# Layers 1 and 2 of a graph network read rows of h in place and scale them on load; every other group is transposed in 32x32 blocks

**Profile.** The page is one execution under the profiler, slowest core; times in us unless marked ns, Lnnn a source line. Parts: engine busy times, 40 slices in busy tenths (PEclk is TensorE's granted clock), DMA queues, the critical chain, the costliest instruction groups (busy, mean ns, idle before and its releaser), DMA issues.

```text
span 2446.6 us, 46059 instructions
## 1 busy us (share of the span) xinstructions
PE 2254.2 (92%) x12779; PEld 1639.0 (67%) x12779; DVE 1295.2 (53%) x4790; ACT 1261.2 (52%) x3025; POOL 1198.2 (49%) x1195
## 2 busy tenths in 40 slices
PE   6989979999998898999999899799999999978884
PEld 6989945555555885555555689566666666668873
DVE  5777733333332663333333267466666666669985
ACT  2344436666663444666666344233333333358884
POOL 6777567424223777723322477761114211257774
PEclk9999989999999999999999999899999999999998
DMA  7899948779776885877977687798888888866685
GB/s 242 280 351 329 350 159 286 270 261 315 260 265 233 239 247 187 288 266 267 310 260 255 225 250 238 185 257 223 224 223 237 234 217 225 225 201 217 204 282 177
DMA packets 556805, 609.36 MB, mean 249 GB/s; under 512 B 259851, under 2 KB 300014, under 8 KB 556554
## 3 DMA queue, kind: packets, MB, share of 16 engines
q1 hardware_dynamic: 518922, 534.31, 68.5%
q0 software_dynamic: 37632, 72.11, 10.3%
HBM read 328.73 MB, written 282.50 MB: 250 GB/s over the span
## 4 chain that ended last, share of the span: by engine, by line
PE 73%; issue 8%; POOL 7%; DVE 6%; DMA 3%; ACT 2%; SPq 1%; POOLq 0%; ACTq 0%; DVEq 0%
PE ps L1077 21%; PE ps L1083 21%; PE ps L1102 11%; PE ps L997 4%; POOL got L516 4%; PE ps L1066 4%; PE ps L1091 4%; PE ps L1022 3%; DVE ystat L909 2%; PE ps L1042 2%; DMA got<-h_rows,src_i 2%; PE ps L1013 1%; POOL hd L546 1%; PE ps L1047 1%; PE ps L1178 1%
## 5 line engine op out<-in xcount | busy, mean ns | idle before, releaser
L546 POOL DMA_INDIRECT hd<-z_rows,dst_i x294 | 293.6, 999 | 902.6 <-DMA z_rows<-z_new 815.8
L1077 PE MATMUL ps<-zT,w 128*128 128x512 f32 x1176 | 558.3, 597 | 12.0 <-DVE zT L818 8.9
L1083 PE MATMUL ps<-vT,w 128*128 128x512 f32 x1176 | 553.3, 593 | 0.0
L1243 ACT ACTIVATE vT<-ps,bn_bias,bn_scale 128x512 f32<-128x512 f32 x588 | 456.6, 777 | 58.6 <-PE ps L1077 20.0
L803 DVE COPY row<-ps 128x512 f32<-128x512 f32 x196 | 135.5, 691 | 607.9 <-PE ps L1091 581.8
L1077 PEld LDWEIGHTS ps<-zT,w 128*128 128x128 f32 x1176 | 224.7, 192 | 294.8 <-issue 276.9
L554 POOL DMA_INDIRECT z_rows<-hd,put_i x294 | 286.5, 974 | 105.5 <-issue 83.5
L997 PE MATMUL ps<-xg 128*128 128x128 f32 (+1 forms) x2352 | 317.5, 281 | 4.7 <-DMA xg<-h_rows 4.5
L997 PEld LDWEIGHTS ps<-xg 128*128 128x128 f32 (+1 forms) x2352 | 294.2, 197 | 5.5 <-DMA xg<-h_rows 5.5
L1083 PEld LDWEIGHTS ps<-vT,w 128*128 128x128 f32 x1176 | 200.7, 191 | 141.0 <-issue 141.0
L1261 ACT ACTIVATE hT<-ps,b_c 128x512 f32<-128x512 f32 x194 | 133.3, 687 | 261.3 <-PE ps L1083 261.3
(11 more groups left out here) (171 smaller groups left out, 3910.7 us busy)
## 6 DMA issues: line engine op xcount, KB each, us to landing
z_rows<-z_new SPq DMA_DIRECT2D x344, 256.0 KB
z<-z_rows SPq DMA_DIRECT2D x294, 256.0 KB, 3.6
h_cols<-hT SPq DMA_DIRECT2D x196, 256.0 KB, 2.6
h_rows<-row SPq DMA_DIRECT2D x196, 256.0 KB, 2.8
xg<-h_rows SPq DMA_DIRECT2D x196, 256.0 KB
got<-h_cols SPq DMA_DIRECT2D x98, 256.0 KB
ea<-h_cols SPq DMA_DIRECT2D x98, 256.0 KB
xg<-y_rows SPq DMA_DIRECT2D x98, 256.0 KB
```

Of the source, the lines that this page charges most:

```text
L546: pool.indirect_dma_start(hd[:, t, :], None, rows, bass.IndirectOffsetOnAxis(dst_i[:, t:t + 1], 0), bounds_check=rows.shape[0] - 1, oob_is ...
L1077: pe.matmul((psU0, psU1)[c][:, :], w1[:, c * D:(c + 1) * D], zT[n % 2][:, :], start=True, stop=True).then_inc(u_up, 1)
L1083: last = pe.matmul(psH[:, :], w2[:, c, :], vT[n % 2][:, c, :], start=c == 0, stop=c == 1)
L1243: act.activation(vT[n % 2][:, c, :], (psU0, psU1)[c][:, :], ACT.Relu, bias=bn_bias[:, c:c + 1], scale=bn_scale[:, c:c + 1]).then_inc(v_up, 1)
```

**Timings so far.**

| what | value |
|---|---|
| median of three runs | 2450.34 us |
| the profiled execution, its span | 2448.7 us, 2446.6 us |
| TensorE matmul busy | 2254.2 us (92%) |
| VectorE, ScalarE, GpSimd busy | 1295.2, 1261.2, 1198.2 us |
| share of the chain that ended last: PE, issue, POOL, DVE | 73%, 8%, 7%, 6% |
| chain, lines of up and down (L1077, L1083) | 21%, 21% |
| chain, transposes of z (L1066) and of h (L1091) | 4%, 4% |
| scaled copy of h, L805 (one) | 0.741 us |
| row put by GpSimd, L554 (98 per layer, one) | 0.974 us |
| DMA moved | 609.36 MB, mean 249 GB/s |

**Task.**

```python
# x: 50000 x 128, 12500 edges sorted by dst, edge_attr 12500 x 128, float32
h, h_list = x, [x]
for l in range(3):
    msg = relu(h[src] + edge_attr)
    agg = segment_sum(msg, dst, num_segments=n)
    z = (1.0 + eps[l]) * h + agg
    u = z @ W1[l] + b1[l]                       # 128 -> 256
    u = gamma[l] * (u - u.mean(0)) * rsqrt(u.var(0) + 1e-5) + beta[l]
    h = relu(relu(u) @ W2[l] + b2[l])           # 256 -> 128
    h_list.append(h)
x = layernorm(x + concatenate(h_list, 1) @ lin_w + lin_b)
g = x @ W.T
x = layernorm(x + segment_sum(g[src], dst, n) + g)
```

**Change tried.** The separate stores of h and of scaled h become one: the rows of h are stored once in the place that z is read from, and the puts of z go over rows of h. After layers 0 and 1 there is one scale per row in HBM, filled with 1 + eps of the next layer; after each layer's row puts, 98 more indirect puts write 1 for the destination rows. The scales are loaded in eight pieces during the group stage before they are used, in both layouts; VectorE multiplies each loaded z group by them in layers 1 and 2. The row puts of layers 1 and 2 wait for all gathers by source and all loads of h of the layer. In layers 0 and 1, odd groups (in the order of work) are loaded in 128-byte pieces and transposed by VectorE in 32x32 blocks; even groups keep the transpose by TensorE. Layer 2 keeps block transposes for all groups, after the scaling. The gathered destination rows are multiplied by 1 + eps when they are added.

```diff
...
+def by_blocks(n):
+    return n >= GROUPS * (LAYERS - 1) or n % 2 == 1
+def blocks_through(n):
+    return sum(by_blocks(m) for m in range(n + 1))
+def plain_through(n):
+    return n + 1 - blocks_through(n)
+def z_landed(n):
+    return sum(64 if by_blocks(m) else 16 for m in range(n % ZS, n + 1, ZS))
...
+PLACES = [0, 14, 28, 2 * (PAIRS - PAIR_0), 54, 68, 82, 96, GROUPS]
+PIECES = len(PLACES) - 1
+def piece_step(k):
+    return max(64 + 4 * k, PLACES[k + 1] + 2)
...
-    H = [None, rows_dram("h1_rows"), rows_dram("h2_rows")]
...
     Z = rows_dram("z_rows")
+    H = [None, Z, Z]
...
+    U = [None] + [nc.dram_tensor(f"scale{l}", [GROUPS * GROUP, 1], F32).ap() for l in (1, 2)]
...
-            def store_z(l, g):
-                k = g % 2
-                sp.wait_ge(z_new_up, l * GROUPS + g + 1)
-                sp.dma_start(Z[ORDER[g]].rearrange("p (r d) -> p r d", r=R), z_new[k][:, :, :]).then_inc(z_stored[k], 16)
+            def fill_scales():
+                sp.wait_ge(scale_up, 2)
+                sp.dma_start(U[1].rearrange("(p n) o -> p (n o)", p=P), scale_r[:, :, :].rearrange("p g r -> p (g r)")).then_inc(scale_fill, 16)
+                sp.dma_start(U[2].rearrange("(p n) o -> p (n o)", p=P),
+                             scale_b[:, :, :].rearrange("p g j -> p (g j)")[:, 0:GROUPS * R]).then_inc(scale_fill, 16)
+            def load_scales(l, k):
+                lo, hi = ORDER[PLACES[k]], ORDER[PLACES[k + 1] - 1] + 1
+                if k == 0:
+                    sp.wait_ge(scale_put, 16 * TILES * l)
+                if l > 1:
+                    sp.wait_ge(z_scaled, GROUPS * (l - 2) + PLACES[k + 1])
+                with nc.allow_non_contiguous_dma("a scale for each row"):
+                    for b in range(4):
+                        sp.dma_start(scale_b[32 * b:32 * (b + 1), lo:hi, :],
+                                     U[l].rearrange("(g c j) o -> c g (j o)", c=32, j=16)[:, lo:hi, :]).then_inc(scale_in, 16)
+                    sp.dma_start(scale_r[:, lo:hi, :],
+                                 U[l].rearrange("(g p r) o -> p g (r o)", p=P, r=R)[:, lo:hi, :]).then_inc(scale_in, 16)
...
                         plain(sp)
-                if l == LAYERS - 1:
-                    if g >= ZS:
-                        sp.wait_ge(block_T, g - ZS + 1)
-                    else:
-                        sp.wait_ge(z_T, n - ZS + 1)
+                if n >= ZS:
+                    sp.wait_ge(z_T, plain_through(n - ZS))
+                    sp.wait_ge(block_T, blocks_through(n - ZS))
+                if by_blocks(n):
...
                 else:
-                    if n >= ZS:
-                        sp.wait_ge(z_T, n - ZS + 1)
...
                             store_h(l, i - 3)
-                            store_z(l + 1, i - 3)
+                        for k in range(PIECES):
+                            if i == piece_step(k):
+                                load_scales(l + 1, k)
...
+            def put_scales(l):
+                pool.wait_ge(scale_fill, 32)
+                for t in range(TILES):
+                    pool.indirect_dma_start(U[l], bass.IndirectOffsetOnAxis(put_i[:, t:t + 1], 0), ones[:, 0:1], None,
+                                            bounds_check=NODES - 1, oob_is_err=False).then_inc(scale_put, 16)
...
+                    for q in range(XS):
+                        pool.wait_ge(x_in[q], 16 * len(range(q, (l + 1) * GROUPS, XS)))
+                    for k in range(RING):
+                        pool.wait_ge(src_in[k], 16 * sum(SIZES[m % NSC] for m in range(k, (l + 1) * NSC, RING)))
                     for k in range(2):
-                        pool.wait_ge(z_stored[k], 16 * PAIRS * l)
+                        pool.wait_ge(dst_in[k], 8 * TILES * (l + 1))
...
                     put_rows(l, c)
+                if l < LAYERS - 1:
+                    put_scales(l + 1)
...
             for k in range(2):
-                pool.wait_ge(z_stored[k], 16 * PAIRS * LAYERS)
+                pool.wait_ge(z_stored[k], 16 * PAIRS)
...
                 dve.wait_ge(dst_in[c % 2], 16 * CT * (l * (CHUNKS // 2) + dst_rank(l, c) + 1))
-                if l == 0:
-                    dve.scalar_tensor_tensor(hd[:, t, :], hd[:, t, :], self_w[:, 0:1], tot[n % TS][:, :], ALU.mult, ALU.add).then_inc(z_row_up, 1)
-                else:
-                    dve.tensor_tensor(hd[:, t, :], hd[:, t, :], tot[n % TS][:, :], ALU.add).then_inc(z_row_up, 1)
+                dve.scalar_tensor_tensor(hd[:, t, :], hd[:, t, :], self_w[:, l:l + 1], tot[n % TS][:, :], ALU.mult, ALU.add).then_inc(z_row_up, 1)
...
+            def scale_z(n):
+                l, g = divmod(n, GROUPS)
+                if g == 0:
+                    dve.wait_ge(scale_in, 80 * PIECES * l)
+                dve.wait_ge(z_in[n % ZS], z_landed(n))
+                if by_blocks(n):
+                    rows, scale = z[n % ZS][:, :].rearrange("p (j a) -> p j a", a=32), scale_b[:, ORDER[g], :]
+                else:
+                    rows, scale = z[n % ZS][:, :].rearrange("p (r d) -> p r d", d=D), scale_r[:, ORDER[g], :]
+                dve.tensor_tensor(rows, rows, scale.unsqueeze(2).to_broadcast(list(rows.shape)), ALU.mult).then_inc(z_scaled, 1)
+            def transpose_blocks(n):
+                dve.wait_ge(z_in[n % ZS], z_landed(n))
+                if n >= GROUPS:
+                    dve.wait_ge(z_scaled, n - GROUPS + 1)
+                dve.wait_ge(u_up, 2 * max(n - 1, 0))
+                dve.transpose(zT[n % 2][:, :].rearrange("p (l c h) -> p h l c", l=4, c=32), z[n % ZS][:, :]).then_inc(block_T, 1)
...
                 dve.tensor_copy(row[k][:, :, :], psR[:, :].rearrange("p (r d) -> p r d", d=D)).then_inc(row_up, 1)
-                dve.wait_ge(z_stored[k], 16 * (PAIRS * l + g // 2))
-                dve.tensor_scalar(z_new[k][:, :, :], psR[:, :].rearrange("p (r d) -> p r d", d=D), self_w[:, l + 1:l + 2], None,
-                                  ALU.mult).then_inc(z_new_up, 1)
...
                         order_tables()
+                        start_scales()
...
                 if l < LAYERS - 1:
+                    n = l * GROUPS
+                    for g in range(4):
+                        if l:
+                            scale_z(n + g)
+                        if by_blocks(n + g):
+                            transpose_blocks(n + g)
                     for g in range(GROUPS):
+                        if l and g + 4 < GROUPS:
+                            scale_z(n + g + 4)
                         copy_h(l, g)
+                        if g + 4 < GROUPS and by_blocks(n + g + 4):
+                            transpose_blocks(n + g + 4)
...
                     for g in range(4):
-                        transpose_blocks(g)
+                        scale_z(l * GROUPS + g)
+                        transpose_blocks(l * GROUPS + g)
...
                         if i + 4 < GROUPS:
-                            transpose_blocks(i + 4)
+                            scale_z(l * GROUPS + i + 4)
...
                             y_add(i)
+                        if i + 4 < GROUPS:
+                            transpose_blocks(l * GROUPS + i + 4)
...
                 q = n % ZS
-                pe.wait_ge(z_in[q], 16 * (n // ZS + 1))
-                pe.wait_ge(zT_up, n)
+                pe.wait_ge(z_in[q], z_landed(n))
+                if n >= GROUPS:
+                    pe.wait_ge(z_scaled, n - GROUPS + 1)
+                pe.wait_ge(zT_up, plain_through(n) - 1)
...
             def up(n):
-                if n < GROUPS * (LAYERS - 1):
-                    pe.wait_ge(zT_up, n + 1)
-                else:
-                    pe.wait_ge(block_T, n - GROUPS * (LAYERS - 1) + 1)
+                if by_blocks(n):
+                    pe.wait_ge(block_T, blocks_through(n))
+                else:
+                    pe.wait_ge(zT_up, plain_through(n))
...
                 n = l * GROUPS
-                if l < LAYERS - 1:
+                if not by_blocks(n):
...
                         up(n + i)
-                    if l < LAYERS - 1 and i + 1 < GROUPS:
+                    if i + 1 < GROUPS and not by_blocks(n + i + 1):
```

More of the change, by code:

```diff
@@ L212, in gnn_kernel @@
         z_new = bufs("z_new", [P, R, D])
+        scale_b = sb("scale_b", [P, GROUPS, 16])
+        scale_r = sb("scale_r", [P, GROUPS, R])
         got_x2 = got + ea
@@ L257, in gnn_kernel @@
         bn_step = sem("bn_step"); bn_var_up = sem("bn_var_up"); bn_std_up = sem("bn_std_up"); bn_up = sem("bn_up")
-        z_in = sems("z_in", ZS); z_T = sem("z_T"); block_T = sem("block_T"); zT_up = sem("zT_up"); u_up = sem("u_up"); v_up = sem("v_up")
+        z_in = sems("z_in", ZS); z_T = sem("z_T"); block_T = sem("block_T"); z_scaled = sem("z_scaled"); scale_up = sem("scale_up"); scale_fill = sem("scale_fill"); scale_put = sem("scale_put"); scale_in = sem("scale_in"); zT_up = sem("zT_up"); u_up = sem("u_up"); v_up = sem("v_up")
```

(31 more changed lines are left out.)

**Estimate beforehand.** The prediction took the matrix engine as the limit in the group stages of layers 0 and 1, and summed 2450 - 42 (transposes) + 12 (later puts) + 4 (stage starts) = 2424 us, range 2404 to 2448.

**Outcome.** Change in run time: +0.26%.

The changed kernel took 2456.19 us (median of 19 runs, 2449.27 to 2464.96) beside 2450.39 us for the kernel before (19 runs, 2444.89 to 2454.41): ratio 1.0026, interval 1.0015 to 1.0038. It is slower by some 4 to 9 us where 26 us less were forecast (2424 us, range 2404 to 2448). The profiled execution took 2450.1 us, with a span of 2448.3 us, near the low end of the kernel's own runs.

The account below looks back on a forecast made before the run.

Parts of the forecast that it names:

- The gain of the transposes: Group stages of layers 0 and 1: TensorE's transpose of z, about 0.43 us, leaves every other group, 42 us less.
- relief of the queues: DMA queues: dropping 196 stores of 256 KB relieves them; 128-byte loads and small scale packets take back part; no us given.
- The later puts: Before group stages of layers 1 and 2: puts over h wait for every gather of sources, some 6 us each, 12 us.
- The start of the stages: Start of group stages: scaling before the first transpose under 1 us each, four block-load issues some 2 us; about 4 us.
- The scale puts: 98 puts hold GpSimd at least 95 us in a 422 us stage, ahead of gathers that wait anyway; no us added.
- The strongest way to the other side: Scale and block loads hold up the in-order load queue, z late, matrix engine idles 0.5 us+ a group: 2470 us; slower 0.09.

**Why the prediction was wrong.**

**The main cause.** Four-byte writes of the new scale table, falling close together in HBM, and the traffic that then met in the same part of the stage took back about three quarters of the gain (32.9 of 43.0 us, 19.8 us of it by the closeness alone); the longer stretches between the group stages, mostly from later puts of z, took more than the rest (13.7 us). Without any scale table in HBM (the scales set once in SBUF, without the scale 1 of the destination rows, all else as changed) the kernel took 2419.7 us, 0.9870 of the kernel before (0.9853 to 0.9886); with the table it took 2456.19 us, 1.0026 (1.0015 to 1.0038). From the profiles, in us:

| what | group stages 0 and 1 | between the stages |
|---|---|---|
| blocks and rows in place, no table: 419.7 to 397.6 and 419.5 to 398.6 | -43.0 | |
| scale loads, no scale puts: to 398.5 and 399.2 | +1.5 | |
| scale puts, 512 bytes apart: to 403.8 and 405.5 | +11.6 | |
| the same puts into the dense table, 4 bytes a row: to 414.5 and 414.6 | +19.8 | |
| row puts wait for all loads and gathers, and a stage starts with a scaling: 181.4 to 187.4 and 180.5 to 188.2 | | +13.7 |

That is +3.6 us; group stage 2 and the two ends of the program give back 2.0 us, and the spans differ by 1.7 us (2448.3 and 2446.6 us). The medians differ by 5.8 us. The profiled run was one of the faster ones, and the rest is not accounted for. The stages and stretches are of one profiled run of each kernel.

**The gain of the transposes, 42 us: right.** The prediction took TensorE's transpose of z, 0.43 us, from every other group. Without the table the two stages came down by 43.0 us. The trace of the changed kernel shows groups of 4.31 us and of 3.87 us in turn until the scale puts begin. The gain came only where the second store of h was dropped, which the prediction named only as relief of the queues. With the blocks put alone into the kernel before, stores of h and of scaled h both kept, the kernel took 2461.2 us, ratio 1.0044 (1.0029 to 1.0059): DMA share 0.91 where it was 0.83, and VectorE waiting 77.9 us in 140 us for a buffer of h.

**The later puts, 12 us: right in size by luck, and the wait was misnamed.** The prediction let the first put wait for the gathers by source, and took the last of them to land a little before the last message was added, at 925.17 us, which gave some 6 us a stage. In the trace of the kernel before, that gather had landed at 920.39 us, only 1.6 us after the first put. The last load of h for the Gram matrix landed at 924.45 us, 5.6 us after it, and the new rule waits for those loads as well; the sum did not name them. In the changed kernel the last gather landed at 916.33 us and the last load of h at 920.05 us, and the first put went out at 921.06 us. With only these waits added to the kernel before, the two stretches between the stages grew by 11.9 us in sum, and it took 2462.43 us, ratio 1.0059 (1.0038 to 1.0080).

**The start of the stages, 4 us: too high.** The prediction added under 1 us a stage for the first scaling and some 2 us for the four issues of a block load. From the issue of the 14th put to the first matmul up the time grew by 0.8 us in layer 1 (6.9 to 7.7) and by 0.7 us in layer 2 (8.1 to 8.8), which is about one scaling on VectorE (0.67 us in the mean). The four issues of a block load did not show. Group stage 2 was 3.8 us shorter, which was not foreseen and whose cause is open.

**The scale puts: the step that failed.** The prediction charged the 98 puts with GpSimd's time alone, at least 95 us of it, and called that hidden; the scales' small packets were to "take back part" of the relief of the queues, without a price. At the first scale puts GpSimd's time was indeed not the cost. What cost was that other transfers slowed as soon as the first scale put had gone out (445.42 us). In the 32 us from 448 us on, 139 GB/s were moved and a 2 KB packet took 194 ns in the mean; 59 of 1762 such packets took over 1 us. With the same puts to addresses 512 bytes apart, 197 GB/s were moved in the same stretch, a 2 KB packet took 93 ns, none over 1 us, TensorE had no idle time, and the kernel took 2432.29 us, ratio 0.9926 (0.9909 to 0.9943). TensorE lost by its idle time and by the lower clock that was granted right after it: 4.3 and 1.9 us at the first stall. The slowing is strongest at the first puts: 194 ns a 2 KB packet from 448 to 480 us, 127 ns from 480 to 520 us, 107 ns from 520 to 570 us. By the reference that fits: destinations are 50000 times the square of a uniform number, sorted, so the first of 98 tiles covers about 50000 / 98^2 = 5 rows, some 20 bytes of table, and later tiles ever more. That the order of the tiles decides where the stall stands was not tried.

The Trainium skill, DMA: Bandwidth & Descriptors (Specifications), gives 512 B as the least transfer for line rate and says that below it the DMA engine does a read-modify-write. No run here shows that mechanism, and the size alone is not what cost: puts of four bytes 512 bytes apart left the other transfers as they were.

**How the slowing came to the end of the kernel.** The strongest way to the other side was said to be that loads of z come late behind scale and block loads in the in-order queue. (The 2470 us given for it count 0.5 us for 98 groups; for all 196 groups of the two stages the sum is 2522 us.) z was not what came late. The copy of h out of PSUM has two buffers, each free only when its store has landed; the store issued at 451.89 us took 12.03 us, the copy waited 10.46 us, and the matmuls down behind it. And GpSimd's time was not all hidden: the scale puts moved the gathers by destination, of which 59 of 98 then fell in the 80 us in which the scale loads begin, against 25 without the puts. That goes with the 11.6 us that the puts cost even when 512 bytes apart, which the prediction had at nothing too. These us are lost while the scales are loaded, after the last put; they are not lost in the kernel in which TensorE transposes every group (2475.4 us), with the dense table, its loads and the moved gathers. So they need the block loads and the shorter period too; whether it is the gathers or something else about the puts that makes them was not separated.

**What to carry to other kernels.**

Few bytes alone do not make a side table of four bytes a row cheap. Give its scattered writes places far apart, or keep the table in SBUF, and read the mean and the longest time of everybody else's packets while it is written; the median did not move here. No run here is a complete kernel of either kind: the one with places 512 bytes apart does not read them back, and the one without the table leaves out the scales of the destination rows. A shorter period of the limiting engine asks the queues for the same bytes in less time, so look for the store with the fewest buffers and ask how late it may land. When work is put into the stream of an idle engine, ask also what stands behind it there, and in which stretch that will now run.

**What the runs showed of the hardware that was not expected.**

- 98 indirect puts of four bytes a row, 1.27 us apart, left the 16 DMA engines moving 139 GB/s while their destinations were closest, with single 2 KB packets of up to 4.4 us. With 512 bytes between the destinations, the same puts went with 197 GB/s in the same stretch and left a 2 KB packet at 93 ns.
- A SyncE issue of a plain 256 KB store, 0.43 us in the median, took 4.64 us in that stretch, while the transfers it queues behind were slow; that the queue held it is not shown.
- Block loads of 256 KB in 128-byte pieces cost 13 ns a packet in the records, so 2048 of them take by estimate 26.6 us of one DMA engine's time (2048 x 13 ns), against 128 packets of 92 ns, 11.8 us, for a plain load.
